# Gathers of the expert results two a step and their sums one tile a step, in an eight-core attention and mixture-of-experts kernel

**Profiler page.** The page is one execution under the profiler, slowest core; times in us unless marked ns, Lnnn a source line. Parts: engine busy times, 40 slices in busy tenths (PEclk is TensorE's granted clock), DMA queues, the critical chain, the costliest instruction groups (busy, mean ns, idle before and its releaser), DMA issues.

```text
span 555.3 us, 16057 instructions; the slowest of 8 cores (545.8 to 555.3 us)
## 1 busy us (share of the span) xinstructions
PE 445.8 (80%) x5846; PEld 358.5 (65%) x5846; DVE 351.8 (63%) x1060; ACT 291.7 (53%) x705; POOL 281.9 (51%) x427
## 2 busy tenths in 40 slices
PE   0789846686889988679989997689899989888566
PEld 0458632364668776568888876577788877666454
DVE  3679665866756767437766666548466675767344
ACT  0122533554745756427755765437465776776433
POOL 9131058976535564345643654345353845588400
PEclk9976957567999999779999999879899999989868
DMA  7138945457862554685863647568735544556962
GB/s 215 68 102 305 191 110 200 172 194 211 256 174 77 136 170 129 191 261 154 250 183 91 163 137 216 175 192 229 231 113 142 134 124 139 163 147 95 77 80 77
DMA packets 82116, 89.91 MB, mean 162 GB/s; under 512 B 7672, under 2 KB 63477, under 8 KB 82040
## 3 DMA queue, kind: packets, MB, share of 16 engines
q1 hardware_dynamic: 80504, 85.74, 53.3%
q0 software_dynamic: 1536, 3.15, 5.4%
HBM read 53.93 MB, written 35.98 MB: 162 GB/s over the span
## 4 chain that ended last, share of the span: by engine, by line
PE 43%; DMA 16%; DVE 15%; issue 8%; SPq 8%; POOL 4%; ACT 4%; DVEq 1%; ACTq 0%; POOLq 0%
PE po L660 9%; SPq L361 5%; PE aux L705 5%; PE lg L604 5%; PE aux L697 5%; PE pk L574 4%; PE tpy L635 4%; DMA band<-eout,row_from 3%; PE tpx L620 3%; DMA prow<-prob 3%; DVE least L1331 2%; DVE lg L1335 2%; DMA band<-skew 2%; PE pk L559 2%; DMA xt<-in_x 2%
## 5 line engine op out<-in xcount | busy, mean ns | idle before, releaser
L1300 DVE TENSOR_REDUCE least<-lg 128x1 f32<-128x512 f32 x128 | 87.9, 687 | 43.8 <-PE lg L604 43.5
L941 ACT ACTIVATE probT<-tpx 128x512 f32<-128x512 f32 x128 | 77.3, 604 | 71.3 <-PE tpx L620 68.1
L1012 POOL TENSOR_TENSOR near_band<-band,consts 128x256 f32<-128x256 f32 x128 | 92.4, 737 | 28.9 <-DVE least L1335 23.2
L1331 DVE TENSOR_REDUCE least<-lg 128x1 f32<-128x256 f32 (+1 forms) x128 | 54.9, 429 | 77.0 <-PE lg L604 76.0
L953 ACT ACTIVATE prob<-lg,nmax 128x256 f32<-128x256 f32 x128 | 60.5, 473 | 45.0 <-DVE nmax L1339 37.1
L660 PE MATMUL po<-probT,vb 128*18 128x128 f32 x2048 | 73.2, 286 | 4.3 <-issue 4.1
L604 PE MATMUL lg<-ka,qa 96*128 96x128 bf16 (+5 forms) x288 | 70.4, 273 | 2.2 <-DVE qlin L1090 1.4
L604 PE MATMUL lg<-kb,qb 96*128 96x384 bf16 (+2 forms) x224 | 64.9, 307 | 8.0 <-DMA kb<-opnd_b 8.0
L635 PE MATMUL tpy<-consts,prob 128*128 128x128 f32 x256 | 54.8, 297 | 13.2 <-ACT probT L958 12.3
L660 PEld LDWEIGHTS po<-probT,vb 128*18 128x18 f32 x2048 | 53.1, 102 | 15.6 <-issue 11.3
L1038 POOL TENSOR_SCALAR mfull<-nmax 128x4 f32<-128x4 f32 x32 | 8.0, 248 | 91.1 <-DVE nmax L1339 91.0
(11 more groups left out here) (192 smaller groups left out, 936.8 us busy)
## 6 DMA issues: line engine op xcount, KB each, us to landing
prow<-prob SPq DMA_DIRECT2D x96, 128.0 KB, 4.6
band<-skew SPq DMA_DIRECT2D x16, 576.0 KB, 5.6
near<-prow SPq DMA_DIRECT2D x64, 128.0 KB, 4.3
wi<-in_wi SPq DMA_DIRECT2D x16, 512.0 KB, 6.0
xn<-in_wo SPq DMA_DIRECT2D x16, 512.0 KB, 6.5
skew<-qlin SPq DMA_DIRECT2D x14, 512.0 KB, 5.5
prow<-prob SPq DMA_DIRECT2D x32, 96.0 KB, 2.1
qb<-opnd_b SPq DMA_DIRECT2D x16, 96.0 KB
```

Of the source, the lines that this page charges most:

```text
L941: a.activation(places(NT // 2, NT), tpx[:], ACT.Exp, scale=-1.0).then_inc(tpx_read, 1)
L1012: p.tensor_tensor(near_band[:, n % NW], band[:, hd % NB, t * P:t * P + WIN], inside[:], ALU.mult).then_inc(unfolded, 1)
L1300: v.tensor_reduce(found[:, 0:1], bank(far_bank(n)), AX.X, ALU.min).then_inc(far_least, 1)
L1331: v.tensor_reduce(found[:, 1:2], yb[:, end:], AX.X, ALU.min)
```

**Old kernel.**

| what | before |
|---|---|
| time, median of 3 (us) | 551.76 (549.52 to 555.64) |
| the profiled execution: its time (us) | 557.23 |
| its span, slowest core (us) | 555.3 |
| spans of the 8 cores (us) | 545.8 to 555.3 |
| mean granted TensorE clock, core 1 | 0.895 |
| busy share PE / DVE / ACT / POOL | 80% / 63% / 53% / 51% |
| DMA, mean over the span | 162 GB/s |

**Computes.**

```python
xn = layernorm(x)
# attention with clipped relative positions (rel = clip(l - m, -64, 64))
logits = (q @ k.T + rel_k + rel_q + pos_pos) / 4
attn = softmax(logits) @ v + sum_m softmax(logits)[l, m] * Ev[rel[l, m]]
# experts: every token chooses 2 of 8, an expert takes its first 128
# (all first choices rank ahead of all second choices; what is over 128 is dropped)
out_e = gelu(expert_in @ wi[e]) @ wo[e]
ffn[t] = sum over the 2 choices k of prob[t, k] * out_e[row(t, k)]
y = x + attn + ffn
```

**Change tried.** Two gathers are issued per step. A gather of choice k counts on a semaphore of its own choice. One tile is summed per step from step 118 on; VectorE waits for the eight gathers of the first choice and for x at step 118, and for the eight of the second choice at step 126. The large attention addition is at step 134 and not at 133.

```diff
 GATHER = MOE_END + 4
-SUMS = 4
-SUM = GATHER + TOPK * NT + 2
+GATHERS = 2
+SUM = GATHER + TOPK * NT // GATHERS - 1
 SPREAD = 12
-FOLD = SUM + TOPK * NT // SUMS
+FOLD = SUM + TOPK * NT
...
-        gathered, sum_ready, y_ready, y_out = sem("gathered"), sem("sum_ready"), sem("y_ready"), sem("y_out")
+        gathered = [sem(f"gathered{n}") for n in range(TOPK)]
+        y_ready, y_out = sem("y_ready"), sem("y_out")
...
-                    if GATHER <= n < GATHER + TOPK * NT:
-
-                        k, t = divmod(n - GATHER, NT)
-                        if n == GATHER:
+                    for m in range(max(0, GATHERS * (n - GATHER)), min(TOPK * NT, GATHERS * (n - GATHER + 1))):
+
+                        k, t = divmod(m, NT)
+                        if m == 0:
...
-                                             bounds_check=E * CAP, oob_is_err=False).then_inc(gathered, 16)
+                                             bounds_check=E * CAP, oob_is_err=False).then_inc(gathered[k], 16)
...
-                        if n == SUM:
-                            dve.wait_ge(gathered, 16 * TOPK * NT)
+                        k, t = divmod(n - SUM, NT)
+                        if k == 0 and t == 0:
                             dve.wait_ge(x_again, 16)
-                        if (n - SUM) * SUMS == NT:
+                        if t == 0:
+                            dve.wait_ge(gathered[k], 16 * NT)
                             dve.drain()
-                        for m in range((n - SUM) * SUMS, (n - SUM + 1) * SUMS):
-                            k, t = divmod(m, NT)
-                            v.scalar_tensor_tensor(xn[:, t, :], spread[k][:, t], gate[:, k, t:t + 1], xn[:, t, :], ALU.mult, ALU.add)
+                        v.scalar_tensor_tensor(xn[:, t, :], spread[k][:, t], gate[:, k, t:t + 1], xn[:, t, :], ALU.mult, ALU.add)
```

**After the run.** The kernel now needs 0.88% more time.

| what | before | after |
|---|---|---|
| time, median of 20 (us) | 552.95 (549.17 to 558.25) | 557.89 (554.69 to 561.51) |
| ratio, 95% interval | | 1.0088 (1.0068 to 1.0108) |
| the profiled execution: its time (us) | 557.23 | 554.69 |
| its span, slowest core (us) | 555.3 | 552.8 |
| spans of the 8 cores (us) | 545.8 to 555.3 | 539.9 to 552.8 |

The account below looks back on a forecast made before the run. The kernel was taken as bound by a chain of steps, about 2.6 us each, until about step 127, then by VectorE's wait for the last gather. Terms -5.4 + 7 - 1 = +0.6 us gave 552.4 us, range 542 to 561.

Parts of the forecast that it names:

- The end hangs on the last gather: Kernel's end: VectorE has no more reductions after 520.5 us and stands before the sums until the last gather lands at 535.9.
- The second choice's gathers are slow: Second eight gathers: taken as slow transfers, 32.3 us from first issue to last landing, the same again after the change.
- The second choice starts 5.5 us sooner: GpSimd's gather steps: with two gathers a step, the second choices start at about 498 us, 5.5 us sooner.
- GpSimd is then behind by 4 to 9 us, most of which others' slack takes up.: Steps with two gathers: GpSimd runs 4 to 9 us late, mostly absorbed by others' slack; no term in the sum.
- VectorE now waits for it at step 126: VectorE's wait for the last gather, landing near 530.5 us, comes at step 126 and not at step 129.
- The first wait, at step 118, finds its tiles landed: Step 118, VectorE's wait for the first choice's gathers: its tiles should have landed already.
- Seven us for what then lies behind the landing: After the last landing: step 127's reductions and three further pipeline steps, formerly under the wait, add about 7 us.
- 1 us back from the lump of sums: Sums near the end: part of the lump goes, 4.27 us for the first eight, saving about 1 us.
- 6 net: From last landing to the end: about 7 us added behind the landing, less 1 us for the sums.
- 5.4: Last gather's landing: moves from 535.9 to near 530.5 us, entered in the sum as -5.4 us.
- The rival that crowding lengthens the second choice's transfers to 38 us: Second choice's gathers: sharing saturated DMA they take 38 us, not 32; end about 559 us; slower by over 1% given 0.32.

**Why the prediction was right about little change and wrong about GpSimd.**

The main cause: step 127 comes 11.1 us later (53.0 against 41.9 us after step 111), and that is more than the 9.2 us by which the rest of the kernel became shorter (30.6 to 21.4 us from step 127 to the last addition). It comes later because with two gathers a step GpSimd falls behind and TensorE waits for its `mparts` twice, 4.9 and 4.8 us on core 1, in steps 116 and 120. Behind this cost stands a second one of nearly the same size: VectorE now needs the last gather at step 126, ahead of step 127, and that gather lands 47.7 to 52.6 us after step 111 (on the five cores whose trace shows it). With `mparts` made in time by VectorE the kernel was no faster, 561.5 us, as this wait took the place of the other. The gathers two a step alone, with the sums left where they were, took 557.96 us, ratio 1.0065 to the kernel before measured beside it; the whole change 557.89 us, ratio 1.0088. The forecast was 552.4 us with a range of 542 to 561, and 41% for a move within 1%. Part of that hit is luck. The forecast had step 127 held up by the landing, 53.3 us after step 111 on core 1 (530.5 - 477.2), and it did come at 53.0 in the median; but on the way there it was GpSimd that took the time, for which nothing was booked, and the landing held up three cores by 0.2 to 1.1 us. And the 0.9% lies just within the 1%.

Point by point:

- The end hangs on the last gather (right). Before, VectorE stood until 535.91 us for a gather issued at 517.86. From step 127 to the last addition is 30.6 us there; in the changed kernel it is 21.4, and 18.8 when the second choice fetches other rows.
- The second choice's gathers are slow (right), and take 32.3 us from first issue to last landing in the new kernel too (right on most cores). On core 0 of the kernel after they ran from 489.29 to 521.55, 32.3 us, on core 1 from 490.62 to 521.94, 31.3 us, and on cores 2 and 3 27.2 and 27.5 us. The prediction did not say why they are slow. It read the DMA share of the first choices' gathers as about half from one stretch; the five stretches run from 0.38 to 0.90. With the first choice's row numbers in their place, the DMA share fell from about 1 to 0.15 to 0.53: 984 to 1008 of the 1024 rows were one and the same, the row of zeros. The Trainium skill ("DMA: Bandwidth & Descriptors", section "Anatomy of one DMA", on the path from GpSimd) gives a fit of 2.0 us plus the bytes at 436 GB/s, by which one gather of 128 KB would take an estimated 2.3 us. With the first choice's rows the median from issue to landing was 3.3 us (core 6); with the second choice's own rows it was 14.1 and 13.9 (cores 0 and 1), and the eight took 27 to 32 us together although GpSimd issued them within 11.7. So here the measurement decides: the fit does not describe the slow ones.
- The second choice starts 5.5 us sooner (right). From step 111 to its first gather: 25.7 to 26.3 us before, 20.3 to 20.6 after.
- "GpSimd is then behind by 4 to 9 us, most of which others' slack takes up." This is the step that failed. GpSimd was behind by about as much as said, 4.9 and 4.8 us at the two waits: a step of 2.04 us became 3.23 us, against 2.8 us or less for the other engines' step. The slack was not there. `mparts` of step 115 is read by TensorE at step 116, one step later, so TensorE waited 9.7 us in all on core 1. `near_band`, made four steps ahead, had slack, and no engine waited for it. That crowded DMA queues made these steps long is ruled out: with the first choice's rows fetched twice the DMA share was 0.15 to 0.53, and step 121 still came at 37.0 us. With `mparts` and `nearA` moved to VectorE in steps 115 and 119, step 121 came at 27.8 us on core 1 in place of 37.0.
- "VectorE now waits for it at step 126": on five of eight cores after, this wait does not show, and on the other three it is 0.2, 0.5 and 1.1 us, because the late GpSimd had brought step 126 back to the landing. The cost of asking early is real, though: with the sums moved alone the wait at step 126 was 15.9 us on core 7 and the time 564.12 us, ratio 1.0161. And with GpSimd's lateness taken away the wait came back, 5.1 us on core 1, and the kernel took 561.5 us, ratio 1.0117. So the change could not have won by GpSimd being in time alone, as far as this edit shows it; it also put some 4 us of work into VectorE's steps.
- The first wait, at step 118, finds its tiles landed: right in the changed kernel, where no core waits there. With `mparts` made in time step 118 comes sooner, and four cores waited 1.1 to 2.4 us.
- Seven us for what then lies behind the landing, 1 us back from the lump of sums: mis-sized. From landing to the last addition core 1 took 15.8 us before (535.91 to 551.67) and 25.8 us after (521.94 to 547.76), 10 us more where 6 net were booked, against a landing 7.1 us sooner where 5.4 were. Those two sum to +2.9 us on core 1 and the cores' medians to +2.8; the timed runs say +4.9. One profiled execution each leaves the difference open.
- The rival that crowding lengthens the second choice's transfers to 38 us and ends the kernel at 559 us: its time was near, its mechanism was not what happened (27.2 to 32.3 us, and not 38). Crowding did show elsewhere. With GpSimd in time, steps 123 to 124 took 4.4 to 14.6 us with the slow rows and 2.3 to 4.5 us with others. On one core TensorE waited 10.8 us of that for the near window's load. The Trainium skill ("DMA: Bandwidth & Descriptors", section "Queues, rings and completion order") says that each DMA engine takes turns between the queues it serves, a packet at a time; a load of SyncE slowed beside gathers of GpSimd agrees with that, but no run here separates it from other ways of sharing.

The two costs hide each other. Fetching other rows alone gave 552.40 us (ratio 0.9985), taking away GpSimd's lateness alone gave 561.5 us (ratio 1.0117), both together 548.92 and 552.19 us (the kernel before beside them: 555.0), with the last addition 10.6 us sooner than in the kernel after (64.8 against 75.4 us after step 111). What one of them blocks, the other blocks until nearly the same moment, about 51 us after step 111.

**What to carry to other kernels.**

An engine that issues gathers has other work behind them in the same queue: before a second one is put into a step, add up that engine's step and look, for each of its products, how many steps lie between writing and reading. Slack is a property of a product, not of an engine; the one with one step of it decides. Before gathers are moved to land earlier, look at which rows they fetch and how long they take, and place the wait for their data behind everything that does not need them.

**What the runs showed of the hardware.**

Indirect gathers of 128 rows of 1 KB, nearly all of them the same row of DRAM, kept the core's DMA engines 78 to 105% busy at 47 to 83 GB/s (core 1 of the changed kernel, 495 to 520 us in stretches of 5; a packet counts in the stretch in which it starts, so a share can pass 100%); with different rows the same gathers left them 15 to 53% busy, at 39 to 155 GB/s with the other traffic. A packet of GpSimd's queue took 0.71 to 1.02 us in the mean of a core with the slow rows and 0.16 to 0.18 with the others, and the loads of the near window, issued by SyncE meanwhile, had landed after a median of 8.9 us (core 0, 488 to 522 us) and not 2.2 (core 6 with other rows, 492 to 525 us). GpSimd's issue of one such gather took 1.0 to 1.4 us whichever rows it named, mostly with 0.27 us between two in a row. On core 1 of the changed kernel the granted clock, 1.00 (2.4 GHz) from 480 to 485 us, was 0.61 over the 5 us in which TensorE had 0.60 us of matmuls, and still 0.70 over the next 5 us with 4.43 us of them, a mix of the two levels.
